# Cross-attention, two layers: pieces of the last output projection moved around the gram products

## The chip, the cores and the metric

One core of a Trainium2 chip runs the whole program. The metric is the device time of one execution in microseconds (us). The kernel before was timed in three runs; the median is compared.

## What is computed

Two cross-attention layers, one after the other, on x of shape (8, 512, 640) with a context of 77 rows of 1024, of which the last 4 are "ip" tokens and 73 are text. 20 heads of 32.

```python
# layer 0: text and ip attention, added
q = heads(x @ Wq.T); out = attend(q, text K, V) + attend(q, ip K, V)
x = out @ Wo.T + bo + x

# layer 1
q = heads(x @ W_q)
probs_t = softmax(q k_t / sqrt(32))                  # text, 73 keys
text_out = probs_t v_t
qsem = l2norm(probs_t @ text_ehs)                    # its norm: through the gram matrix of the context
fused = q k_ip / sqrt(32) + 0.5 * (qsem . l2norm(ip_ehs))
ip_out = (softmax(fused) * spatial_mask) v_ip        # 4 keys
x = (text_out + ip_out) @ W_out + b_out + x
```

## The kernel before, in words

`context_block` first makes keys, values and the gram matrix of each context. `attention_block` then goes through 16 items of work, m = 0 to 15 (8 batches in layer 0, then the same 8 in layer 1), in a software pipeline: `schedule` calls `half(n, par, cur, prev, nxt)` on each engine, and in half n the queries of m = n are projected while the attention of m = n - 1 is finished and its output projected. A half has 10 slots. The last half, n = 16, has `cur` None: no queries are left, and TensorE has only what remains of m = 15. This document speaks of that last half, "the tail".

The work of one m is cut into 5 groups of 4 heads (g = 0 to 4), and each group into two units (unit i = 2g or 2g + 1). A unit of layer 1 goes through these steps, each engine doing its own in a fixed order that the slots set:

- `scores` (L1179, TensorE) into `s_ps`; `softmax_front` (L1031, VectorE); `exponentials` (L986, L993, ScalarE: one copy and 8 pairs of an exponential and a read of the sum); `key_sums_inverse` (L1053, VectorE); `normalise` (L815, GpSimd). The unit of a scores step is a pair of row tiles.
- `transposes` (L1202, TensorE): 8 transposes of two heads into the two banks of `t_ps`; ScalarE copies both banks to `pT` (L966, semaphore `t_copied`). The unit is here a pair of heads. `pT` has two buffers, for even and odd groups.
- `gram_product(..., hh)` (L1218, TensorE), one per head hh = 0 and 1: 4 matmuls (the trace shows 8 rows for them) of the copied head with the gram matrix `gm`, into the first bank of `t_ps` (hh = 0) or into `g_ps` (hh = 1). hh = 0 waits for `t_copied` of the unit. hh = 1 waits until VectorE has read `g_ps` of the unit before.
- `context_product(..., hh)` (L1065, VectorE) multiplies the bank by `e` into `prod`.
- per group, after both units: `copy_dot` (L1003, ScalarE), `context_norm` (L1074, L1076, VectorE), `ip_logits` (L823, L826, L832, GpSimd: a power of -0.5, a product, a sum), `ip_front` (L1081, L1083, VectorE), an exponential (L955, ScalarE), `ip_back` (L1089, L1091, L1094, L1100 and the transpose L1106, VectorE). SyncE then puts the transposed ip probabilities below the text ones in `pT` with four small DMAs (`place_ip`, L792, semaphore `ip_in`).
- `values_product` (L1237, TensorE), called pv below: 4 matmuls of probabilities by values into `o_ps`; it waits for `ip_in` of its group. ScalarE copies the result to the high half of `o_hl` (L1007), VectorE makes the low half (L1019, semaphore `o_lo`).

The waits in the code that bind two of these across engines in the tail:

```python
                # ScalarE, before the copy of unit 2g into pT
                        if layer == 1 and hp == 0 and not (isinstance(m, int) and m == B and g < 2):
                            act.wait_ge(pv_ready, G * m + g - 1)
                # TensorE, transposes of unit i
                if layer == 1 and not first(m - B, i):
                    pe.wait_ge(prod_done, 20 * (m - B) + 2 * i - 1)
                # TensorE, gram_product with hh == 1
                    pe.wait_ge(prod_done, 20 * r + 2 * i)
```

In the tail, VectorE's order is, slot by slot: slot 0: product (6,0), low half of group 1, reciprocal, `ip_front` of group 2; slot 1: `ip_back` of group 2, products (6,1) and (7,0); slot 2: product (7,1), norm of group 3, product (8,0), low half of group 2, `ip_front` of group 3; slot 3: `ip_back` of group 3, products (8,1) and (9,0); slot 4: product (9,1), norm of group 4, low half of group 3, `ip_front` of group 4; slot 5: `ip_back` of group 4; slot 6: low half of group 4, then five additions of bias and residual (L1157), each followed by a store of 256 KB. Here (i,hh) is the product of unit i, head hh, and the same pair names the gram product that it reads.

The output projection of m = 15 sits in five PSUM banks, one for each 128 output rows c = 0 to 4 (`tail_banks`: the two of `proj_ps`, the two of `s_ps`, and the first of `t_ps`, the last one free only after the last gram products). A piece (c, ks) adds the contraction chunks ks to bank c: 3 matmuls of 128x512 for each k (L1260). Chunk k can be added once the low half of group k is made. 75 such matmuls in all; the last 15 (k = 4) follow the pv of group 4. The table `TAIL` says which pieces stand in which slot; `project_tail` issues them.

Of the kernel before, what the change touches and what calls it, by code (L numbers as in the profile page):

```python
# [579 lines left out]
def attention_block(nc, xs, split_weights, bias, keys, values, mask, values_ip, gram, wq_hl, wo_hl, x_hl):  # L580
# [7 lines left out]
    with ExitStack() as ctx:  # L588
# [100 lines left out]
        def s_unit(*a):  # L689
            return of(*a, lag=1, count=2 * G)  # L690

        def t_unit(*a):
            return of(*a, lag=4, count=2 * G)

        def pv_unit(*a):
            return of(*a, lag=PV_LAG[0], count=G, stride=2, layers=(0,)) or ip_pv_unit(*a)
# [17 lines left out]
        def first(m, i=0):  # L714

            return isinstance(m, int) and m == 0 and i == 0
# [29 lines left out]
        def store_out(sp, m, par, c, layer, source=None):  # L746
# [8 lines left out]
        tail_res = [x_hl[:, 0, c, :].bitcast(F32) for c in range(KC)]  # L755
        tail_outs = [e[:, c, 0:S] for c in range(KC)]

        TAIL = {0: [(0, [0])], 1: [(0, [1]), (1, [0, 1])], 2: [(2, [0, 1])], 3: [(0, [2]), (1, [2]), (2, [2]), (3, [0, 1, 2])],
                4: [(4, [0, 1, 2])], 5: [(0, [3]), (1, [3]), (2, [3]), (3, [3]), (4, [3])]}

        def load_w1(sp, i, c):

# [400 lines left out]
        def _(pe):  # L1163
# [41 lines left out]
            def gram_product(m, mp, i, layer, hh):  # L1205
                g, hp = divmod(i, 2)
                r = m - B
                c = 20 * r + 2 * i + hh
                if hh == 0:
                    pe.wait_ge(t_copied, 10 * m + i + 1)  # L1210
                    if i == 0:
                        pe.wait_ge(gm_in[mp], 8 * PARTS * (r - mp) + 16 * PARTS)
                if hh == 1 and not first(r, i):

                    pe.wait_ge(prod_done, 20 * r + 2 * i)
                buf = pT[(mp * G + g) % 2]
                for t in range(NT):
                    mm = nc.tensor.matmul(g_bank[hh][:, t, :], buf[0:WIN, 2 * hp + hh, t * P:(t + 1) * P], gm[0:WIN, mp, :],  # L1218
                                          start=(t == 0), stop=(t == NT - 1), skip_group_check=True)
                mm.then_inc(g_ready, 1)  # L1220

            def values_product(m, mp, g, layer):
                pe.wait_ge(t_copied, 10 * m + 2 * g + 2)
                if g == 0:
                    pe.wait_ge(val_in, values_count(m, layer))
                if layer == 1:
                    if g == 0:
                        pe.wait_ge(valip_in, 16 * (m - B + 1))
                    pe.wait_ge(ip_in, 16 * (P // BLK) * (G * (m - B) + g + 1))
                if not first(m, g):  # L1230

                    pe.wait_ge(o_lo, G * m + g)
                buf = pT[(mp * G + g) % 2]
                rows = (WIN, WIN_IP)[layer]
                for h in range(HG):
                    at = g * P + h * D
                    mm = nc.tensor.matmul(o_ps[h * D:(h + 1) * D, :], val[0:rows, at:at + D], buf[0:rows, h, :],  # L1237
                                          start=True, stop=True, tile_position=(0, h * D))
                mm.then_inc(pv_ready, 1)

            def project_tail(n, par, parts):
                for c, ks in parts:

                    pe.wait_ge(o_lo, G * (n - 1) + ks[-1] + 1)
                    if ks[0] == 0:
                        pe.wait_ge(w1_in[c], 32)

                        if c < 2:
                            pe.wait_ge(y_out, G * (n - 1))
                        elif c < 4:  # L1250
                            pe.wait_ge(exp_done, 10 * n)
                        else:
                            pe.wait_ge(t_copied, 10 * n)
                            pe.wait_ge(prod_done, 20 * B)
                    project(tail_banks[c], wo_hl, o_hl[1 - par], c, ks)

            def project(bank, w, rhs, c, ks, k_of=KC):
                for k in ks:
                    for a, b in PASSES:
                        mm = nc.tensor.matmul(bank, w[:, a, k, c * P:(c + 1) * P], rhs[:, b, k, :],  # L1260
                                              start=(k == 0 and a == b == 0), stop=(k == k_of - 1 and a == 1))
                return mm
# [13 lines left out]
            def output_bank(n, prev, c, last_k):  # L1276
                pe.wait_ge(o_lo, G * (n - 1) + last_k + 1)
                if c < 2:
                    pe.wait_ge(q_lo, G * n + G + c - 1)
                else:  # L1280
                    pe.wait_ge(y_out, G * (n - 1) + c - 1)
                if prev == 1:
                    pe.wait_ge(w1_in[c], 32)

            def half(n, par, cur, prev, nxt):
                has_cur, has_prev, more = cur is not None, prev is not None, nxt is not None
                for slot in range(SLOTS):
                    a = (n, par, cur, prev, slot)
                    pu = pv_unit(*a)
                    if pu and pu[3] == 0:  # L1290
                        values_product(*pu)
                    tu = t_unit(*a)
                    gu = tu if tu and tu[3] == 1 else None
                    su = s_unit(*a)
                    q = slot < G and has_cur
                    late_scores = su and su[2] == 0 and q
                    early_scores = su and not late_scores and su[3] == 1
                    if early_scores:
                        scores(*su)
                    if tu:  # L1300
                        transposes(*tu)
                    if su and not late_scores and not early_scores:
                        scores(*su)
                    if pu and pu[3] == 1:
                        values_product(*pu)
                    if q:
                        bank = proj_ps[slot % 2][:]
                        query_bank(n, slot, has_prev)
                        project(bank, wq_hl, x_hl, slot, range(1))
                        if late_scores:  # L1310
                            scores(*su)
                        project(bank, wq_hl, x_hl, slot, range(1, 3))
                        if gu:
                            gram_product(*gu, 0)
                        project(bank, wq_hl, x_hl, slot, range(3, KC - 1))
                        if slot == 0 and not first(n):
                            pe.wait_ge(x_lo, KC * n)
                        project(bank, wq_hl, x_hl, slot, range(KC - 1, KC)).then_inc(qp_ready, 1)
                        if gu:
                            gram_product(*gu, 1)  # L1320
                    elif has_cur and has_prev:
                        o_of = o_hl[1 - par]
                        c = slot - G
                        out_bank = lambda c: proj_ps[(G + c) % 2][:]
                        split = prev == 1 and c < 2
                        output_bank(n, prev, c, KC - 2 if split else KC - 1)
                        project(out_bank(c), wo_hl, o_of, c, range(3))
                        if gu:
                            gram_product(*gu, 0)
                        project(out_bank(c), wo_hl, o_of, c, range(3, KC - 1))  # L1330
                        if not split:
                            project(out_bank(c), wo_hl, o_of, c, range(KC - 1, KC)).then_inc(op_ready, 1)
                        elif c == 1:
                            pe.wait_ge(o_lo, G * n)
                            for d in range(2):
                                project(out_bank(d), wo_hl, o_of, d, range(KC - 1, KC)).then_inc(op_ready, 1)
                        if gu:
                            gram_product(*gu, 1)
                    else:
                        if gu:  # L1340
                            gram_product(*gu, 0)
                        if not has_cur:
                            project_tail(n, par, TAIL.get(slot, []))
                        if gu:
                            gram_product(*gu, 1)
                        if not has_cur and slot == G + 1:
                            pe.wait_ge(o_lo, G * n)
                            for c in range(KC):
                                project(tail_banks[c], wo_hl, o_hl[1 - par], c, [KC - 1]).then_inc(op_ready, 1)
# [35 lines left out]
```

## Time and profile before

| | |
|---|---|
| median of 3 runs | 1281.21 us (1279.53 to 1282.85) |
| the profiled execution's own time | 1280.84 us |
| its span, first to last instruction | 1279.1 us |
| mean granted TensorE clock | 0.991 of full |
| TensorE busy | 1238.4 us, 97% |
| VectorE, ScalarE, GpSimd busy | 58%, 49%, 35% |

The profile is read from the general to the particular: the page's engine row first, then the tail: the chain of waits that ended last, the timeline of the instructions, the row of SyncE, and windows with the granted clock. 1 in the clock column is 2.4 GHz, 0.5 is 1.2 GHz.

### The profile page before, as it was taken

The numbers are of one execution on the slowest core, as the hardware profiler recorded it, in microseconds if no ns is written. First come the engines' busy times: TensorE is split into PE (matmuls) and PEld (weight loads), VectorE is DVE, ScalarE is ACT, GpSimd is POOL, SyncE is SP. The second block draws the span as 40 slices with busy tenths as digits, with TensorE's granted clock in tenths as the row PEclk, the third lists the DMA queues.
The fourth block names the chain that finished last, engine by engine and source line by source line (L and its number), as shares of the span: only waits on it lengthen the run. The fifth ranks groups of instructions, "written<-read, shape, count | busy, mean of one in ns | idle before, by whom it ended". The sixth has DMA issues, their size and how long they took to land.

```text
span 1279.1 us, 23614 instructions
## 1 busy us (share of the span) xinstructions
PE 1238.4 (97%) x7742; PEld 1032.3 (81%) x7742; DVE 744.4 (58%) x1363; ACT 630.7 (49%) x2013; POOL 445.8 (35%) x391
## 2 busy tenths in 40 slices
PE   8999988999999999999999999999999999999986
PEld 8999976787777777777788888888888888888864
DVE  4334457666666666665446666666666666666653
ACT  4323425444444444444655655555665555656530
POOL 1200014333241423323244443544435444454331
PEclk9999999999999999999999999999999999999997
DMA  6788622232231313235233231312213122130111
GB/s 235 251 299 301 236 50 50 71 91 87 58 104 46 114 44 99 70 116 154 71 120 92 56 90 42 89 27 74 73 43 89 31 77 67 49 98 22 58 61 43
DMA packets 105354, 123.08 MB, mean 96 GB/s; under 512 B 43579, under 2 KB 69163, under 8 KB 104975
## 3 DMA queue, kind: packets, MB, share of 16 engines
q1 hardware_dynamic: 101551, 104.80, 27.4%
q0 software_dynamic: 3680, 16.78, 3.8%
q8 instruction: 61, 1.00, 0.3%
q14 instruction: 62, 0.51, 0.1%
HBM read 82.95 MB, written 37.26 MB: 94 GB/s over the span
## 4 chain that ended last, share of the span: by engine, by line
PE 77%; DVE 3%; ACT 3%; issue 2%; POOL 1%; SPq 0%; DMA 0%; DVEq 0%; ACTq 0%; POOLq 0%
PE a_proj_ps L1260 40%; PE a_t_ps L1202 10%; PE a_s_ps L1179 10%; PE a_o_ps L1237 6%; PE a_t_ps L1218 5%; PE a_g_ps L1218 4%; ACT a_e L993 2%; PE a_s_ps L1260 1%; ACT a_pT L966 1%; DVE a_o_hl L1019 1%; DVE a_prod L1065 1%; DVE a_row_max L1031 0%; PE a_t_ps L1260 0%; DMA a_pT<-a_pipT 0%; DVE a_q_hl L1137 0%
## 5 line engine op out<-in xcount | busy, mean ns | idle before, releaser
L815 POOL TENSOR_TENSOR a_e<-a_e,a_den 128x616 f32<-128x616 f32 (+1 forms) x160 | 191.3, 1195 | 588.3 <-DVE a_den L1053 588.3
L1260 PE MATMUL a_proj_ps<-x_hl,wq_hl 128*128 128x512 f32 x1200 | 306.4, 400 | 3.2 <-PEq L123 3.2
L1260 PE MATMUL a_proj_ps<-a_o_hl,wo_hl 128*128 128x512 f32 x1155 | 297.6, 402 | 5.6 <-DVE a_o_hl L1019 5.6
L1260 PEld LDWEIGHTS a_proj_ps<-x_hl,wq_hl 128*128 128x128 f32 x1200 | 217.9, 189 | 61.5 <-issue 16.9
L1260 PEld LDWEIGHTS a_proj_ps<-a_o_hl,wo_hl 128*128 128x128 f32 x1155 | 210.7, 190 | 61.4 <-issue 12.6
L966 ACT ACTIVATE a_pT<-a_t_ps 96x1024 f32<-96x1024 f32 x160 | 163.5, 1022 | 154.6 <-PE a_t_ps L1202 90.2
L993 ACT ACTIVATE a_e<-a_s_ps,a_row_max 128x73 f32<-128x73 f32 x640 | 194.2, 337 | 0.0
L1179 PE MATMUL a_s_ps<-a_key_bd,a_q_hl 128*128 128x308 f32 x960 | 174.6, 317 | 5.0 <-issue 2.7
L1202 PEld LDWEIGHTS a_t_ps<-a_ident,a_e 128*96 128x96 f32 x1280 | 141.7, 126 | 41.0 <-issue 30.2
L1202 PE MATMUL a_t_ps<-a_ident,a_e 128*96 128x128 f32 x1280 | 167.4, 274 | 2.1 <-ACT a_pT L966 2.1
L1179 PEld LDWEIGHTS a_s_ps<-a_key_bd,a_q_hl 128*128 128x128 f32 x960 | 139.0, 189 | 12.9 <-issue 7.5
L993 ACT ACTIVATION_READ_ACCUMULATOR a_e<-a_s_ps,a_row_max 128x1 f32 x640 | 142.8, 223 | 0.0
L823 POOL TENSOR_TENSOR a_rnorm<-a_norm,a_neg_half 128x16 f32<-128x16 f32 x40 | 116.4, 2911 | 64.5 <-DVE a_norm L1076 63.9
L1065 DVE TENSOR_TENSOR a_prod<-a_t_ps,a_e 128x308 f32<-128x308 f32 x80 | 38.3, 479 | 156.3 <-PE a_t_ps L1218 156.3
L975 ACT ACTIVATE a_e<-a_e 128x616 f32<-128x616 f32 x80 | 57.5, 719 | 130.5 <-DVE a_e L1035 130.5
L1033 DVE TENSOR_REDUCE a_row_max<-a_s_ps 128x8 f32<-128x616 f32 x80 | 63.8, 797 | 79.3 <-PE a_s_ps L1179 79.1
L807 POOL TENSOR_TENSOR x_hl<-a_xraw,x_hl 128x512 fp32r<-128x512 f32 x75 | 96.2, 1283 | 0.0
L1237 PE MATMUL a_o_ps<-a_pT,a_val 96*32 96x512 f32 (+1 forms) x640 | 86.1, 610 | 9.9 <-issue 6.2
L1218 PEld LDWEIGHTS a_t_ps<-a_gm,a_pT 96*128 96x128 f32 x640 | 84.2, 192 | 14.3 <-ACT a_pT L966 8.0
L1218 PEld LDWEIGHTS a_g_ps<-a_gm,a_pT 96*128 96x128 f32 x640 | 84.4, 192 | 6.9
L1218 PE MATMUL a_t_ps<-a_gm,a_pT 96*128 96x96 f32 x640 | 83.1, 273 | 5.7 <-ACT a_pT L966 5.7
L1041 DVE TENSOR_REDUCE a_den<-a_e 128x8 f32<-128x616 f32 x80 | 63.6, 795 | 40.1 <-ACT a_e L975 40.1
(103 smaller groups left out, 1333.1 us busy)
## 6 DMA issues: line engine op xcount, KB each, us to landing
a_res<-xT SPq DMA_DIRECT2D x40, 256.0 KB, 3.0
x1T<-a_outs SPq DMA_DIRECT2D x40, 256.0 KB, 3.1
a_xraw<-x1T SPq DMA_DIRECT2D x40, 256.0 KB, 2.8
a_xraw<-xT SPq DMA_DIRECT2D x35, 256.0 KB, 2.8
a_res<-x1T SPq DMA_DIRECT2D x35, 256.0 KB, 3.2
outT<-a_outs SPq DMA_DIRECT2D x35, 256.0 KB, 3.1
keys<-kst SPq DMA_DIRECT2D x20, 308.0 KB, 3.5
a_key_bd<-keys SPq DMA_DIRECT2D x320, 19.2 KB, 2.2
```

The source lines that it names most:

```text
L807: nc.gpsimd.tensor_tensor(x_hl[:, 1, k, :], xraw[(par * KC + k) % 2][:], x_hl[:, 0, k, :].bitcast(F32), ALU.subtract).then_inc(x_lo, 1)
L815: nc.gpsimd.tensor_tensor(v, v, r.unsqueeze(3).to_broadcast([P, 2, HG, keys_of(layer)]), ALU.mult).then_inc(prob_done, 1)
L823: nc.gpsimd.tensor_tensor(rnorm[:], norm2[:], neg_half[:], ALU.pow).then_inc(rnorm_done, 1)
L966: nc.scalar.activation(buf[0:WIN, 2 * hp:2 * hp + 2, :], t_ps[0:WIN], ACT.Copy).then_inc(t_copied, 1)
L993: ex = nc.scalar.activation(e_v[g][:, 2 * tp + b, h, 0:L_TEXT], s_ps[:, b, h * L:h * L + L_TEXT], ACT.Exp, bias=row_max[:, k:k + 1], accum ...
L1033: nc.vector.tensor_reduce(mx, src, AX.X, ALU.max).then_inc(max_done, 1)
L1041: nc.vector.tensor_reduce(den[:, 0, :].rearrange("p (t h) -> p t h", h=HG), pair_view((m, mp, i, layer)), AX.X, ALU.add).then_inc(den_done, 1)
L1179: mm = nc.tensor.matmul(s_ps[:, b, 0:GL], q_hl[:, a, g, t * P:(t + 1) * P], key_bd[:, w, g, :], start=(a == w == 0), stop=(a == 1))
L1202: mm = nc.tensor.transpose(t_ps[0:WIN, hh, t * P:(t + 1) * P], e[:, g, at:at + WIN], ident[:])
L1218: mm = nc.tensor.matmul(g_bank[hh][:, t, :], buf[0:WIN, 2 * hp + hh, t * P:(t + 1) * P], gm[0:WIN, mp, :], start=(t == 0), stop=(t == NT - ...
L1237: mm = nc.tensor.matmul(o_ps[h * D:(h + 1) * D, :], val[0:rows, at:at + D], buf[0:rows, h, :], start=True, stop=True, tile_position=(0, h ...
L1260: mm = nc.tensor.matmul(bank, w[:, a, k, c * P:(c + 1) * P], rhs[:, b, k, :], start=(k == 0 and a == b == 0), stop=(k == k_of - 1 and a == 1))
```

## The change

It touches the tail alone (n = 16), and there the order of TensorE's instructions. Before, a slot's pieces stood between the two gram products of the unit. Now the pieces of slots 0 to 3 stand ahead of both (`TAIL_FIRST`, smaller ones), the two gram products follow each other, and the rest of the pieces comes in slots 4 and 5, behind the last gram product (`TAIL_LAST`). No instruction is added or removed. All other engines keep their order.

```diff
-        TAIL = {0: [(0, [0])], 1: [(0, [1]), (1, [0, 1])], 2: [(2, [0, 1])], 3: [(0, [2]), (1, [2]), (2, [2]), (3, [0, 1, 2])],
-                4: [(4, [0, 1, 2])], 5: [(0, [3]), (1, [3]), (2, [3]), (3, [3]), (4, [3])]}
+        TAIL_FIRST = {0: [(0, [0])], 1: [(0, [1]), (1, [0])], 2: [(1, [1]), (2, [0])], 3: [(2, [1]), (3, [0])]}
+        TAIL_LAST = {4: [(3, [1]), (0, [2]), (1, [2]), (2, [2]), (3, [2]), (4, [0, 1, 2])],
+                     5: [(0, [3]), (1, [3]), (2, [3]), (3, [3]), (4, [3])]}
...
-                        if gu:
-                            gram_product(*gu, 0)
                         if not has_cur:
-                            project_tail(n, par, TAIL.get(slot, []))
-                        if gu:
-                            gram_product(*gu, 1)
+                            project_tail(n, par, TAIL_FIRST.get(slot, []))
+                        for hh in range(2 if gu else 0):
+                            gram_product(*gu, hh)
+                        if not has_cur:
+                            project_tail(n, par, TAIL_LAST.get(slot, []))
```

TensorE, slots 1 and 2 of the tail. Before (L1218 is a gram product, `a_t_ps` for head 0 and `a_g_ps` for head 1; L1202 the transposes of the next unit, L1237 the pv of group 2, L1260 projection matmuls):

```order
 L1202 MATMUL a_t_ps<-a_ident,a_e 96x128 x8
 L1218 MATMUL a_t_ps<-a_gm,a_pT 128x96 x4
 L1260 MATMUL a_proj_ps<-a_o_hl,wo_hl 128x512 x9
 L1218 MATMUL a_g_ps<-a_gm,a_pT 128x96 x4
 L1202 MATMUL a_t_ps<-a_ident,a_e 96x128 x8
 L1237 MATMUL a_o_ps<-a_pT,a_val 32x512 x4
 L1218 MATMUL a_t_ps<-a_gm,a_pT 128x96 x4
 L1260 MATMUL a_s_ps<-a_o_hl,wo_hl 128x512 x6
 L1218 MATMUL a_g_ps<-a_gm,a_pT 128x96 x4
```

The same place now (the lines of the file are one higher, L1219 for L1218 and so on):

```order
 L1203 MATMUL a_t_ps<-a_ident,a_e 96x128 x8
 L1261 MATMUL a_proj_ps<-a_o_hl,wo_hl 128x512 x6
 L1219 MATMUL a_t_ps<-a_gm,a_pT 128x96 x4
 L1219 MATMUL a_g_ps<-a_gm,a_pT 128x96 x4
 L1203 MATMUL a_t_ps<-a_ident,a_e 96x128 x8
 L1238 MATMUL a_o_ps<-a_pT,a_val 32x512 x4
 L1261 MATMUL a_proj_ps<-a_o_hl,wo_hl 128x512 x3
 L1261 MATMUL a_s_ps<-a_o_hl,wo_hl 128x512 x3
 L1219 MATMUL a_t_ps<-a_gm,a_pT 128x96 x4
 L1219 MATMUL a_g_ps<-a_gm,a_pT 128x96 x4
```

The 9 and the 6 projection matmuls between the two gram products are gone from there; 6 and 6 stand ahead of them.

TensorE, slots 3 to 5 of the tail, up to the pv of group 4. Before:

```order
 L1202 MATMUL a_t_ps<-a_ident,a_e 96x128 x8
 L1218 MATMUL a_t_ps<-a_gm,a_pT 128x96 x4
 L1260 MATMUL a_proj_ps<-a_o_hl,wo_hl 128x512 x6
 L1260 MATMUL a_s_ps<-a_o_hl,wo_hl 128x512 x12
 L1218 MATMUL a_g_ps<-a_gm,a_pT 128x96 x4
 L1237 MATMUL a_o_ps<-a_pT,a_val 32x512 x4
 L1260 MATMUL a_t_ps<-a_o_hl,wo_hl 128x512 x9
 L1260 MATMUL a_proj_ps<-a_o_hl,wo_hl 128x512 x6
 L1260 MATMUL a_s_ps<-a_o_hl,wo_hl 128x512 x6
 L1260 MATMUL a_t_ps<-a_o_hl,wo_hl 128x512 x3
 L1237 MATMUL a_o_ps<-a_pT,a_val 32x512 x4
```

Now:

```order
 L1203 MATMUL a_t_ps<-a_ident,a_e 96x128 x8
 L1261 MATMUL a_s_ps<-a_o_hl,wo_hl 128x512 x6
 L1219 MATMUL a_t_ps<-a_gm,a_pT 128x96 x4
 L1219 MATMUL a_g_ps<-a_gm,a_pT 128x96 x4
 L1238 MATMUL a_o_ps<-a_pT,a_val 32x512 x4
 L1261 MATMUL a_s_ps<-a_o_hl,wo_hl 128x512 x3
 L1261 MATMUL a_proj_ps<-a_o_hl,wo_hl 128x512 x6
 L1261 MATMUL a_s_ps<-a_o_hl,wo_hl 128x512 x6
 L1261 MATMUL a_t_ps<-a_o_hl,wo_hl 128x512 x9
 L1261 MATMUL a_proj_ps<-a_o_hl,wo_hl 128x512 x6
 L1261 MATMUL a_s_ps<-a_o_hl,wo_hl 128x512 x6
 L1261 MATMUL a_t_ps<-a_o_hl,wo_hl 128x512 x3
```

The 18 matmuls between the last unit's gram products are gone from there; 6 stand ahead of the pair, and between the pv of group 3 and that of group 4 stand now 39 in place of 24.

## Rows read from the trace of the kernel before

**Rows 1.** Granted clock and span of the core, and the page's engine row.

```profile
core 0: 1279.1 us, clock 0.991
...
PE 1238.4 (97%) x7742; PEld 1032.3 (81%) x7742; DVE 744.4 (58%) x1363; ACT 630.7 (49%) x2013; POOL 445.8 (35%) x391
```

**Rows 2.** The chain that ended last, in the tail: start us, duration us, what.

```profile
1232.74 1.13 PE a_t_ps L1218 x8
1233.87 3.36 PE a_proj_ps L1260 x9
1237.23 1.19 PE a_g_ps L1218 x8
1238.41 0.88 PE a_t_ps L1202 x8
...
1249.45 2.73 PE a_s_ps L1260 x12
1252.18 0.87 PE a_g_ps L1218 x8
...
1259.71 6.16 issue
1265.88 1.97 PE a_o_ps L1237 x8
...
1269.24 2.93 PE a_proj_ps L1260 x6
...
1274.73 1.04 PE a_t_ps L1260 x3
...
1275.80 0.75 DVE a_e L1157
```

**Rows 3.** Timeline, slots 0 and 1: start us, us, engine, line, operation.

```profile
1231.68 1.00 ACT L966 ACTIVATE a_pT<-a_t_ps 96x1024 f32<-96x1024 f32 x1
...
1232.82 0.71 DVE L1106 STREAM_TRANSPOSE a_pipT<-a_pip 128x512 f32<-128x512 f32 x1
1233.46 0.44 DVE L1065 TENSOR_TENSOR a_prod<-a_g_ps,a_e 128x308 f32<-128x308 f32 x1
```

**Rows 4.** Timeline, slots 2 and 3.

```profile
1238.45 0.48 DVE L1065 TENSOR_TENSOR a_prod<-a_g_ps,a_e 128x308 f32<-128x308 f32 x1 [4.07 <-PE a_g_ps L1218]
...
1239.22 1.06 PE L1237 MATMUL a_o_ps<-a_pT,a_val 100*32 100x512 f32 x8
...
1240.41 1.02 ACT L966 ACTIVATE a_pT<-a_t_ps 96x1024 f32<-96x1024 f32 x1 [1.18 <-PE a_o_ps L1237]
...
1241.49 1.13 PE L1218 MATMUL a_t_ps<-a_gm,a_pT 96*128 96x96 f32 x8 [1.20 <-ACT a_pT L966]
...
1243.05 0.68 DVE L1019 TENSOR_TENSOR a_o_hl<-a_o_ps,a_o_hl 128x512 fp32r<-128x512 f32 x1
...
1244.34 0.22 DVE L1081 TENSOR_REDUCE a_ip_max<-a_logit 128x16 f32<-128x64 f32 x1 [0.60 <-POOL a_logit L832]
...
1246.15 0.71 DVE L1106 STREAM_TRANSPOSE a_pipT<-a_pip 128x512 f32<-128x512 f32 x1
1246.79 0.44 DVE L1065 TENSOR_TENSOR a_prod<-a_g_ps,a_e 128x308 f32<-128x308 f32 x1
```

**Rows 5.** Timeline, group 4's last transpose and its four ip DMAs on SyncE.

```profile
1260.79 0.71 DVE L1106 STREAM_TRANSPOSE a_pipT<-a_pip 128x512 f32<-128x512 f32 x1
...
1261.53 2.68 SPq L792 DMA_DIRECT2D a_pT<-a_pipT  x4
```

**Rows 6.** Windows: busy time of each engine, then granted clock, DMA share, GB/s.

```profile
1234.50:1234.75 0.25, 0.25 (x2) 0.25 (x1) 0.00 (x0) 0.00 (x0) 0.00 (x0) 0.50 0.00 0
1237.75:1238.00 0.25, 0.25 (x4) 0.25 (x4) 0.00 (x0) 0.00 (x0) 0.00 (x0) 0.95 0.00 0
...
1261.75:1262.00 0.25, 0.00 (x0) 0.00 (x0) 0.00 (x0) 0.00 (x0) 0.00 (x0) 0.50 0.00 0
...
1275.25:1275.50 0.25, 0.25 (x2) 0.04 (x1) 0.25 (x1) 0.00 (x0) 0.00 (x0) 0.85 1.03 393
```

## The prediction, made before the changed kernel was run

> **What bounds the kernel now.** The page first: TensorE is busy 97% of the span at a mean clock of 0.991 [rows 1]. Up to the last half batch it is the bound and the change leaves it alone. So I read only the tail, from about 1225 us on, in four views. In the chain that ended last [rows 2] one sees that the end hangs on a single late event: the second gram product of unit 9, over at 1253.05. From it to the pv of group 4 at 1265.88 go 12.83 us: two VectorE steps, the GpSimd power, ip softmax, transpose, four DMAs. The chain names this hole only at its end, as 6.16 us of "issue": TensorE ran out of matmuls at 1259.71 and waited for the DMAs. From that pv on everything is serial: pv 1.97, then 1.39 until the first of the last 15 matmuls at 1269.24, these until 1275.77, the last addition until 1276.55, and 2.55 for the last store and the end of the span. The second thing to see in [rows 2] is what stands ahead of the late event: 18 projection matmuls between unit 9's two gram products, of which the last 12 take 2.73 us (0.2275 each), and 9 between those of unit 7, 3.36 us. In the timeline [rows 3, 4] one sees what each VectorE and ScalarE step waited for, and in the windows [rows 6] the clock: it falls to half twice in the tail, from about 1234.4 to 1237.8, and from about 1261.7 to 1275.3, which takes in the whole last stretch. A matmul of 512 columns there costs 6.53 / 15 = 0.435 us, a pv 1.97 in place of 1.06 [rows 2, 4].
>
> **The change, part by part.** TensorE's matmuls stay 75 in the tail; only their places move. "(i,hh)" is the gram or VectorE product of unit i, head hh.
>
> Slot 0: 3 matmuls go into a gap of TensorE and (6,1) comes 0.7 us earlier. This gains nothing: VectorE reads it at 1233.46, behind the ip softmax of group 2, and ScalarE copies unit 7 at 1231.68, behind the same softmax [rows 3]. Slot 1: the 6 matmuls ahead of (7,0) fit into the gap before 1232.74. (7,0) stays. (7,1) now stands right behind it, but g_ps is free only when VectorE's product (6,1) ends, 1233.46 + 0.44 = 1233.90 [rows 3]. With 0.05 for the semaphore and 1.13 as for (7,0) it is over at 1235.1 in place of 1237.23 + 1.19 = 1238.4: 3.3 us earlier, mostly the 3.36 us of the 9 matmuls. The norm chain of group 3, which began with the product at 1238.45 and reached ip_front at 1244.34 [rows 4], is then ready 3.3 earlier, at about 1241.0.
>
> Slot 2, a new wait. The pv of group 2 needs the ip DMAs. Group 2's transpose ends at 1232.82 + 0.71 = 1233.53 [rows 3] and does not move. The only row where TensorE really waited for such DMAs is group 4's: transpose over at 1261.50, pv at 1265.88, lag 4.38 us, 2.68 of it the issue on SyncE [rows 2, 5]. So pv of group 2 is at 1237.9, against 1239.22, and TensorE, done with the transposes of unit 8 near 1235.7 (full clock) or 1236.4 (my estimate at half), stands 1.5 to 2.2 us. Behind it in the queue are 6 matmuls and (8,0); ScalarE's copy of unit 8 also waits for this pv (1240.41, 1.19 behind it [rows 4]), so that comes to 1239.1. (8,0) then starts when the 6 matmuls are done: 1237.9 + 1.0 + 6 x 0.2275 = 1240.3 at full clock, 1237.9 + 1.97 + 6 x 0.435 = 1242.5 at half. I take the middle, 1241.4, which is where it was (1241.49 [rows 4]): the wait for the DMAs eats what slots 1 and 2 won. (8,1) follows at once. VectorE does product (8,0) to 1243.05 and the low half of group 2 to 1243.7 and can then begin ip_front, in place of 1244.34: 0.6 us gained. Transpose of group 3 over at 1246.86 - 0.6 = 1246.2, product (8,1) over at 1247.23 - 0.6 = 1246.6 [rows 4].
>
> Slot 3, the main term. Transposes of unit 9 and 6 matmuls fit before the copy of unit 9, (9,0) runs at about 1245.5 to 1246.4, and (9,1) waits for product (8,1), not for 18 matmuls: 1246.65 + 1.13 = 1247.8, against 1253.05. 5.3 us earlier. The chain of 12.83 us behind it would put the ip values of group 4 at 1260.6.
>
> Slots 4 and 5, what is late next. TensorE has now 39 matmuls in place of 24 between the last two pv, and all queue behind the pv of group 3, which waits for its own DMAs: 1246.2 + 4.38 = 1250.6. TensorE stands there some 3 us. From there 1.0 + 39 x 0.2275 = 9.87 us at full clock: 1260.5, the same as the chain. At half clock a matmul costs 0.2075 more. The bounds are none of it at half (1260.5) and all of it (1250.6 + 1.97 + 39 x 0.435 = 1269.5). I take a stretch at half as long as the first one of [rows 6], 3.4 us, in which half the work is lost, 1.7 us, since that is the row where matmuls followed each other without a hole after a gap, as here: 1262.2. So TensorE, not the chain, sets the pv of group 4: 1262.2 against 1265.88, 3.7 us gained.
>
> The Trainium skill's page "TensorE: Matmul & The Clock Gate", section "HAM oscillation — how this bites in real kernels", says that bursts of matmuls with a DMA wait before each start at the half clock every time. By it each of the two new waits buys slow matmuls, and it speaks against this change; with all of the 39 at half the pv of group 4 would come 3.6 us later than before, not 3.7 earlier.
>
> The end. The hole of 6.16 us before the pv of group 4 is gone, TensorE comes to it out of 39 matmuls, and only the wait of 1.39 us for the two halves of o is left, of a length at which the clock held in slot 2 before (TensorE idle 1.20 us [rows 4]). So I take full clock: pv 1.06 in place of 1.97, a gain of 0.9. The 15 matmuls take 3.41 us, and then VectorE's five additions of 0.75 us [rows 2] set the pace: 0.9 to the first (3 x 0.2275 and 0.2 of drain, as in the 7.3), 5 x 0.78 for all, 4.8 us, in place of 1276.55 - 1269.24 = 7.3. A gain of 2.5. The stores (the DMA queues moved 393 GB/s in [rows 6], 0.67 us for 256 KB) keep up, so 2.55 us stay.
>
> Sum: 3.7 + 0.9 + 2.5 = 7.1 us. The profiled execution took 1280.84 us (span 1279.1 and 1.74 around it), so 1273.7; it lies 0.37 below the median of the runs, so 1274.1 against that. I say 1274.0, 0.56% less. About 0.3% (3.8 us) is what a measurement of this kernel can tell from no change.
>
> **Rivals.**
> (a) Full clock throughout. (8,0) at 1240.3, ip_front at 1242.6, transpose of group 3 over at 1245.1, (9,1) over at 1246.7, pv of group 4 at 1259.5: 2.7 us less than forecast, 1271.3. For it: the gap before slot 1's gram products may no longer lead to a fall. Against: TensorE's holes of 1.5 to 3 us in slots 2 and 4.
> (b) The clock is at half again in the last stretch, through the low stretch being placed later. Then the 0.9 and 2.5 are not won: 1277.4. For it: after 1261.7 the clock stayed low for 13.6 us although TensorE worked twice in them [rows 6]. Against: before that it had stood 6 us.
> (c) The gram products won in slots 1 and 2 bring nothing at all, since the DMA wait takes it back. (9,1) then starts behind product (8,1) at 1247.23, pv of group 3 at 1251.2, group 4's 0.6 later: 1274.7. It counts with the forecast, and shows that slot 3 carries it.
> (d) Slower. The clock stays at half from slot 2 to the end. (8,0) at 1242.5 and group 3's chain 1.1 later, pv of group 3 at 1251.7, all 39 matmuls at half: pv of group 4 at 1270.6, and the end at half as before (1276.55 - 1265.88 + 2.55 = 13.2), 1283.8 + 1.74: 1285.6, against the median 1286.0. It decides from 26 of the 39 matmuls at half on (5.4 us of slack by 0.2075). This is where the page's rule leads if every burst stays cold. Against it: in [rows 6] the clock rose at 1237.8 while matmuls ran without a hole, and 39 in a row are more than stood there.
> (e) The new order doesn't reach the end: the DMAs of group 3, or something else on SyncE or VectorE, are late by as much as the 18 matmuls were, and the time stays at 1281. Nothing in the rows does this; SyncE has only place_ip in the tail.
>
> **How the numbers follow.** Forecast with (c) 0.62, (a) 0.15, (b) 0.15, (d) 0.04, (e) 0.04. Faster by over 0.3% means below 1277.4: the forecast, (a) and half of (b), 0.85. Same: the rest of (b), and (e), 0.11. Slower: (d), 0.04. The range goes from (a) less what the runs scatter below their median (1.7, cut to 1.3), 1270.0, to (b) and 1.1 of scatter, 1278.5.
>
> **What would show it.** Right: the second gram product of unit 9 over near 1248; VectorE's product (6,1) the releaser of (7,1), and (8,1) that of (9,1); TensorE standing 1.5 to 2 us before the pv of group 2 and about 3 before that of group 3; nearly no hole before the pv of group 4; clock 1.0 in the last 15 matmuls, additions 0.78 apart. Wrong: a hole before the pv of group 4 with a late GpSimd power, so that the chain still binds; last matmuls 0.435 apart; or (9,1) late behind the ip softmax of group 3 by more than 2 us.

## The result, and the profile after

The changed kernel takes 1272.51 us (median of 5 runs, 1271.22 to 1275.63), the kernel before 1281.21 (5 runs, 1279.53 to 1282.85): ratio 0.9943, 95% interval 0.9927 to 0.9958. By the ratio that is 7.3 us less, between 5.4 and 9.4; the two medians lie 8.7 us apart. 7.1 were forecast, and with them 1274.0 us.

The page and the view of the core give, against [rows 1]:

```profile
core 0: 1269.5 us, clock 0.996
...
PE 1235.3 (97%) x7742; PEld 1029.4 (81%) x7742; DVE 744.0 (59%) x1363; ACT 630.4 (50%) x2013; POOL 445.9 (35%) x391
```

The two spans differ by 9.6 us, more than the change made. A zero that both kernels share is the start of the pv of group 1, ahead of which nothing was changed: 1224.68 us before, 1222.05 now. So 2.63 us of the difference lie in front of the tail, where TensorE was at half clock in two stretches (169.5 to 172.5 and 668 to 671 us are within them) in the profiled execution before, and in none now. From that zero to the end of the span it is 54.4 us before and 47.5 now: 6.9 us. I call this "the tail" below, and times in it are told from the zero.

The chain that ended last, in the tail (as [rows 2]: start, duration, what):

```profile
1231.34 1.44 PE a_g_ps L1219 x8
1232.78 1.71 PE a_t_ps L1203 x8
1234.48 0.81 issue
1235.30 1.94 PE a_o_ps L1238 x8
1237.23 1.58 PE a_proj_ps L1261 x3
...
1239.57 0.87 PE a_t_ps L1219 x8
...
1244.46 1.07 PE a_g_ps L1219 x8
1245.53 2.83 issue
1248.36 1.29 PE a_o_ps L1238 x8
...
1259.36 0.68 PE a_t_ps L1261 x3
1260.04 1.04 PE a_o_ps L1238 x8
...
1262.48 1.65 PE a_proj_ps L1261 x6
...
1265.49 0.69 PE a_t_ps L1261 x3
```

The 6.16 us hole before the pv of group 4 is gone. In its place are two smaller ones, 0.81 before the pv of group 2 and 2.83 before that of group 3, both waits for ip DMAs. The 15 matmuls of the last stretch take 3.70 us (1262.48 to 1266.18), not 6.53.

The timeline, as [rows 3, 4, 5]:

```profile
1222.05 1.06 PE L1238 MATMUL a_o_ps<-a_pT,a_val 100*32 100x512 f32 x8
...
1230.84 0.44 DVE L1066 TENSOR_TENSOR a_prod<-a_g_ps,a_e 128x308 f32<-128x308 f32 x1
...
1231.34 1.20 PEld L1219 LDWEIGHTS a_g_ps<-a_gm,a_pT 96*128 96x128 f32 x8 [0.25 <-DVE a_prod L1066]
...
1243.27 0.71 DVE L1107 STREAM_TRANSPOSE a_pipT<-a_pip 128x512 f32<-128x512 f32 x1
...
1243.91 0.44 DVE L1066 TENSOR_TENSOR a_prod<-a_g_ps,a_e 128x308 f32<-128x308 f32 x1
1244.40 1.13 PE L1219 MATMUL a_g_ps<-a_gm,a_pT 96*128 96x96 f32 x8
...
1253.28 0.71 DVE L1107 STREAM_TRANSPOSE a_pipT<-a_pip 128x512 f32<-128x512 f32 x1
```

(7,1) and (9,1) now start 0.05 us behind the end of VectorE's product of the unit before (1230.84 + 0.44, 1243.91 + 0.44). At (9,1) two ways meet: the chain above comes to it over TensorE's own queue, which has no hole from the pv of group 2 on, and (9,1) starts 0.98 us behind (9,0) (1243.42 in the timeline) where (8,1) starts 0.87 behind (8,0). So product (8,1) holds it back by 0.1 us only. The transpose of group 4 ends at 1253.99; its DMAs, at the lag of 4.38 us that [rows 2, 5] gave, were in at 1258.4, and the pv began at 1260.0. So it is TensorE's queue that sets this pv, 1.6 us behind the ip chain.

Windows with the granted clock (the third number from the end):

```profile
1231.75:1232.00 0.25, 0.25 (x5) 0.25 (x3) 0.02 (x1) 0.00 (x0) 0.00 (x0) 1.00 0.00 0
1232.25:1232.50 0.25, 0.25 (x3) 0.25 (x3) 0.00 (x0) 0.00 (x0) 0.00 (x0) 0.50 0.14 16
1238.50:1238.75 0.25, 0.25 (x2) 0.15 (x2) 0.00 (x0) 0.25 (x1) 0.17 (x1) 0.50 0.00 0
1239.00:1239.25 0.25, 0.25 (x3) 0.21 (x2) 0.00 (x0) 0.00 (x0) 0.00 (x0) 1.00 0.00 0
...
1249.25:1249.50 0.25, 0.25 (x4) 0.00 (x0) 0.00 (x0) 0.00 (x0) 0.25 (x1) 0.50 0.00 0
1252.25:1252.50 0.25, 0.25 (x2) 0.20 (x1) 0.22 (x1) 0.00 (x0) 0.00 (x0) 0.52 0.00 0
...
1262.50:1266.25 3.75, 3.67 (x15) 2.72 (x15) 2.77 (x5) 0.00 (x0) 0.00 (x0) 1.00 0.29 111
```

Two stretches at half clock (1.2 GHz): from about 1232.0 to 1238.8, with the hole of 0.81 us in it, and from about 1249.1 to 1252.5, right behind the hole of 2.83. The last 15 matmuls are at full clock.

### The profile page after: what moved, and what is told of

Its sections match the earlier page's. It is cut to its first block, busy times and chain, and to the rows that moved or that the text cites. A ratio compares the mean times of both kernels' runs of the same rounds, so it can differ in the third digit from the quotient of the medians.

```text
span 1269.5 us, 23614 instructions
## 1 busy us (share of the span) xinstructions
PE 1235.3 (97%) x7742; PEld 1029.4 (81%) x7742; DVE 744.0 (59%) x1363; ACT 630.4 (50%) x2013; POOL 445.9 (35%) x391
## 3 DMA queue, kind: packets, MB, share of 16 engines
q1 hardware_dynamic: 101551, 104.80, 27.1%
## 4 chain that ended last, share of the span: by engine, by line
PE 75%; DVE 4%; ACT 3%; issue 2%; DMA 1%; POOL 1%; SPq 0%; DVEq 0%; ACTq 0%; POOLq 0%
PE a_proj_ps L1261 39%; PE a_t_ps L1203 10%; PE a_s_ps L1180 10%; PE a_o_ps L1238 6%; PE a_t_ps L1219 5%; PE a_g_ps L1219 4%; ACT a_e L994 2%; DMA x1T<-a_outs 1%; PE a_s_ps L1261 1%; DVE a_o_hl L1020 1%; DVE a_prod L1066 1%; POOL x_hl L808 0%; DVE a_e L1036 0%; POOL a_e L816 0%; DVE a_row_max L1034 0%
## 5 line engine op out<-in xcount | busy, mean ns | idle before, releaser
L1219 PEld LDWEIGHTS a_t_ps<-a_gm,a_pT 96*128 96x128 f32 x640 | 83.7, 191 | 9.1 <-ACT a_pT L967 2.8
L1219 PEld LDWEIGHTS a_g_ps<-a_gm,a_pT 96*128 96x128 f32 x640 | 83.9, 192 | 6.7 <-DVE a_prod L1066 0.2
L1219 PE MATMUL a_t_ps<-a_gm,a_pT 96*128 96x96 f32 x640 | 82.5, 272 | 1.8 <-ACT a_pT L967 1.8
```

## The experiments

Twelve kernels ran. All tails are those of one profiled execution each; times are medians of all runs, ratios are against the kernel before, timed in the same batch of runs. "(9,1)" is the end of unit 9's second gram product, "pv 4" the start of the pv of group 4, "last" the time from there to the end of the span.

```
kernel                        (9,1)   pv 4   last   tail    time us   ratio (95%)
before                        28.37  41.20  13.17  54.37   1281.21
changed                       23.48  37.92   9.54  47.46   1272.51   0.9943 (0.9927-0.9958)
e1 slot 3 only                25.61  39.59   9.55  49.14   1275.24   0.9957 (0.9943-0.9971)
e2 slots 0-2 only             25.78  38.59  12.71  51.30   1278.13   0.9985 (0.9973-0.9998)
e3 before, last hole filled   29.73  42.50  11.10  53.60   1276.76   0.9981 (0.9965-0.9997)
e4 changed, pv 3 hole filled  23.28  36.17   9.55  45.72   1271.97   0.9934 (0.9916-0.9951)
g1 before, 3 holes filled     28.64  41.46  10.99  52.45   1276.00   0.9962 (0.9948-0.9977)
g2 changed, holes filled      21.85  34.70   9.55  44.25   1269.68   0.9919 (0.9902-0.9936)
g3 slot 2 pieces before pv    22.72  35.61   9.55  45.16   1269.93   0.9928 (0.9907-0.9949)
f1 12 pieces before pv 3      23.42  36.21  10.85  47.06   1273.58   0.9943 (0.9926-0.9960)
h0 before, all filled         27.06  39.87   9.56  49.43   1274.34   0.9949 (0.9931-0.9967)
h1 slot 3 only, filled        23.63  36.43   9.53  45.96   1271.66   0.9928 (0.9912-0.9944)
h2 slots 0-2 only, filled     25.73  38.53   9.54  48.07   1274.97   0.9955 (0.9937-0.9972)
h3 g2 and two DMA queues      21.30  34.09   9.56  43.65   1270.01   0.9914 (0.9898-0.9930)
```

"pv 4" less "(9,1)" is 12.8 to 12.9 in before, e2, e3, e4, g1, g2, g3, h0, h1, h2, h3 and f1: there the ip chain sets the pv of group 4, or both meet. It is 14.4 in the changed kernel and 14.0 in e1: there TensorE's 39 matmuls do. "last" is 9.55 at full clock, 13.17 at half.

How far two traces can be compared is seen where TensorE's order is the same. The kernel before and e3 are the same up to the wait for the pv of group 4, and yet (9,1) is over at 28.37 and at 29.73: the half clock of slot 1 was shorter in the one (9.7 to 13.1) than in the other (7.6 to 14.4). The changed kernel, e4 and f1 are the same up to unit 9's second gram product and give 23.48, 23.28 and 23.42. Where the clock stays full the steps repeat: g1 and h0, with the same order of real work, start (8,0) at 15.51 both. So a difference of tails of up to 1.4 us says little where the clock was low.

### Half of the change

e1 puts slots 0 to 2 back, e2 slot 3:

```diff
 # e1
+        TAIL_MID = {0: [(0, [0])], 1: [(0, [1]), (1, [0, 1])], 2: [(2, [0, 1])]}     # between the gram products
+        TAIL_FIRST = {3: [(3, [0])]}                                                 # TAIL_LAST as changed
 # e2
+        TAIL_FIRST = {0: [(0, [0])], 1: [(0, [1]), (1, [0])], 2: [(1, [1]), (2, [0])], 3: [(2, [1])]}
+        TAIL_MID = {3: [(0, [2]), (1, [2]), (2, [2]), (3, [0, 1, 2])]}
+        TAIL_LAST = {4: [(4, [0, 1, 2])], 5: [(0, [3]), (1, [3]), (2, [3]), (3, [3]), (4, [3])]}
```

> Slots 0 to 2 of the tail as before the change, slot 3 and after as changed (3 matmuls ahead of unit 9's two gram products, 39 behind). My theory: the second gram product of unit 9 is freed by VectorE's product (8,1), which slots 0 to 2 move by only 0.6 us, so this keeps nearly all of the gain: from the pv of group 1 to the end of the span 48.1 us (changed kernel 47.5, kernel before 54.4), time 1273 to 1275 us. Rival, each removed matmul counts alike (18 of 33 of the 7.0 us): 50.6 us and 1277.4 us.

> Slots 0 to 2 as changed, slot 3 with 18 matmuls between unit 9's two gram products as before. My theory: the time is won back by the waits for the ip DMAs and the second gram product of unit 9 comes at most 0.6 us earlier; the hole of about 6 us before the pv of group 4 and the half clock behind it stay: tail 53.8 to 54.4 us, time 1280.6 us. Rival, each removed matmul counts alike (15 of 33): tail 51.2 us, 1278.0 us.

e1: tail 49.1, ratio 0.9957, 5.5 us less than before (3.7 to 7.3). e2: tail 51.3, ratio 0.9985, 1.9 us less (0.3 to 3.5). Most of the gain is slot 3's, but e2 missed my figure in both measures and met the rival's in one, the tail. The reason that I gave for e1 did not hold either: product (8,1) was over at 1249.05 there and (9,1) started at 1249.68, directly behind (9,0), which had waited for ScalarE's copy of unit 9 until 1248.71. The clock blurs both: e1 was at half from 7.6 to 14.4 in the tail, before from 9.7 to 13.1, so its pv of group 2 came 1.4 us late; e2 was at half from 9.5 to 12.9, the changed kernel from 10.0 to 16.8. So the question had to be put again without the clock.

### The clock alone

Spare matmuls are put into TensorE's holes. They write the bank that the next pv overwrites, once VectorE has read it, and the output stays the same:

```diff
+            def keep_warm(n, par, pu, count):
+                if count:
+                    pe.wait_ge(o_lo, G * pu[0] + pu[2])
+                for _ in range(count):
+                    nc.tensor.matmul(o_ps[:], wo_hl[:, 0, 0, 0:P], o_hl[1 - par][:, 0, 0, :], start=True, stop=True)
...
+                    if not has_cur:
+                        keep_warm(n, par, pu, WARM.get(slot, 0))     # e3: {6: 24} on the kernel before, e4: {4: 12}
                     if pu and pu[3] == 1:
                         values_product(*pu)
```

> The kernel before with 24 spare matmuls of 128x512 put into the hole of 6.16 us ahead of the pv of group 4 (into the bank that this pv overwrites, so the output is the same); nothing else moves. It prices the clock term alone. My theory: they take 5.5 us, the clock stays full, pv 1.06 in place of 1.97 and the last stretch 4.8 in place of 7.3: 3.4 us less, tail 51.0 us, time 1277.8 us. Rival, the gain of the change lies in the order alone and the last stretch is not set by the clock: tail 54.4 us and 1281.2 us.

> The changed kernel with 12 spare matmuls in the hole of 2.83 us ahead of the pv of group 3 (into the bank that this pv overwrites). My theory: the fall of the clock behind that hole makes the 39 matmuls 1.6 us late, so TensorE and not the ip chain sets the pv of group 4; with full clock both meet, tail 45.9 us, time about 1270.9 us. Rival, the ip chain of 12.8 us sets that pv anyway: no change, tail 47.5 us, 1272.5 us.

e3 is half a success: 2.4 us less (0.4 to 4.5), where 3.4 were expected and 0 by the rival. In the traces the tail is only 0.8 us shorter (53.6; 51.0 expected): "last" is 2.1 shorter, but pv 4 came 1.3 later, behind a longer half clock in slot 1, and this execution, 1280.86 us, was the slowest of e3's 12. Timeline of TensorE, then windows:

```profile
1261.69 5.60 PE L1263 MATMUL a_o_ps<-a_o_hl,wo_hl 128*128 128x512 f32 x24
1267.96 1.07 PE L1239 MATMUL a_o_ps<-a_pT,a_val 100*32 100x512 f32 x8 [0.67 <-issue]
```

```profile
1266.00:1270.00 4.00, 2.36 (x14) 0.94 (x12) 0.29 (x1) 0.60 (x1) 0.00 (x0) 1.00 0.06 9
1271.00:1273.50 2.50, 2.50 (x7) 1.93 (x6) 0.93 (x2) 0.00 (x0) 0.00 (x0) 0.50 0.00 0
```

The pv now takes 1.07, but the holes that are left, 0.67 before it and 1.43 behind it, let the clock fall once more in the middle of the last stretch: "last" is 11.1. This is not the same in every execution: of the 12 runs of e3, four with a mean clock of 0.993 took 1280.4 to 1280.9 us and two with 0.999 took 1272.8.

e4 came out in its profile as the theory has it: no half clock behind the pv of group 3, pv of group 4 at 36.2 in place of 37.9, 12.9 behind (9,1), tail 45.7 against 45.9 expected. Its ratio, 0.9934, lies on the right side of the changed kernel's 0.9943, but the intervals overlap. That TensorE and not the chain was the bound in the changed kernel stands by the profile alone; at full clock the two meet.

g1 and g2 filled more holes (g1: 8 in slot 1, 3 in slot 3, 24 ahead of the pv of group 4; g2: 5 in slot 1, 6 and 12 ahead of the pv of groups 2 and 3):

> The kernel before with spare matmuls in three holes of TensorE (8 in slot 1 ahead of unit 7's first gram product, 3 in slot 3 ahead of unit 9's, 24 ahead of the pv of group 4), into the bank that the next pv overwrites. With the next one it takes the clock out of the comparison. My theory: no half clock in the tail; slot 1's 9 matmuls cost 2.05 in place of 3.36 us and the last stretch 9.55 in place of 13.2: tail about 49 us, time about 1276 us. Rival, the holes and not the clock make the time: tail 54 us, 1279 us.

> The changed kernel with spare matmuls in its holes (5 in slot 1 ahead of unit 7's gram products, 6 ahead of the pv of group 2, 12 ahead of that of group 3). My theory: no half clock in the tail; the pv of group 2 and 6 matmuls behind it at full clock bring unit 8's gram products 1 to 2 us earlier, so the tail is 44.5 us and the time about 1270 us; against the kernel before with its holes filled 4.5 us remain, which is the order's own part of the gain. Rival, the gain is the clock alone: both filled kernels take the same.

g1's time was as expected (1276.0), its profile was not: half clock from 16.4 to 19.8 and again in the last stretch, tail 52.5. It had left the hole in slot 2 open; h0 below fills that too and has no such fall. g2 met its figures: no half clock up to the last matmul, tail 44.25 (44.5 expected). These rows of g2's chain show TensorE without a hole of more than 0.02 us from the spare matmuls (L1263) to the pv of group 4:

```profile
1244.72 2.78 PE a_o_ps L1263 x12
1247.50 0.02 issue
1247.51 1.06 PE a_o_ps L1239 x8
...
1256.96 0.68 PE a_t_ps L1268 x3
1257.64 1.04 PE a_o_ps L1239 x8
```

### The order alone

h0 is the kernel before with all four holes filled (slot 2's with 5 matmuls of 384 columns into `g_ps`, after VectorE's product of unit 7). h1 and h2 are e1 and e2 with their holes filled. Together with g2 they split the order's own gain.

> The kernel before with all four holes of TensorE in the tail filled by spare matmuls: 8 in slot 1, 5 of 384 columns in slot 2 ahead of unit 8's first gram product (into g_ps, after VectorE has read it), 3 in slot 3, 24 ahead of the pv of group 4. First of three kernels that split the order's own gain by slots, the clock left out. My theory: no half clock up to the pv of group 4, second gram product of unit 9 over 26.6 us after the pv of group 1, tail 49.0 us. Rival, clock stays low somewhere all the same: tail over 51 us.

> Slots 0 to 2 as before, slot 3 and after as changed, holes filled with spare matmuls (8, 5 of 384 columns, 12 ahead of the pv of group 3). My theory: the second gram product of unit 9 over at 22.1, tail 44.5 us, so slot 3 alone makes 4.5 us at full clock. Rival, every removed matmul counts alike: 46.4 us.

> Slots 0 to 2 as changed, slot 3 as before, holes filled with spare matmuls (5 in slot 1, 6 ahead of the pv of group 2, 24 ahead of that of group 4). My theory: the second gram product of unit 9 over at 26.0, tail 48.4 us, so slots 0 to 2 alone make 0.6 us at full clock. Rival, every removed matmul counts alike: 46.8 us.

h0: no half clock, (9,1) at 27.1 (26.6 expected), tail 49.4 (49.0). The order alone is worth h0 less g2: 49.43 - 44.25 = 5.2 us. Timed, the ratios of the two (0.9949 and 0.9919) lie 3.8 us apart, and their intervals overlap by a little, so the timed runs agree with the sign and leave the size open. Slots 0 to 2 alone, h0 less h2: 1.4 us; expected were 0.6, by the rival 2.2. Slot 3 on top of them, h2 less g2: 3.8 us; by the expected figures 4.1 (48.4 less 44.3), by the rival's 2.5. h1 is blurred: its clock was at half from 3.4 to 6.8, ahead of the spare matmuls, and its pv of group 2 came 0.7 us late (13.94); with that taken off its tail is 45.3, 0.8 over my 44.5. Then slots 0 to 2 on top of slot 3 bring about 1.0, not 1.4: the shares depend on the order of taking them. So both theories of the shares were off, and the runs show why slots 0 to 2 are worth more than I had counted. TensorE in h0, slots 2 and 3:

```profile
1239.95 1.13 PE L1221 MATMUL a_t_ps<-a_gm,a_pT 96*128 96x96 f32 x8
1240.87 1.63 PE L1269 MATMUL a_s_ps<-a_o_hl,wo_hl 128*128 128x512 f32 x6
1242.34 1.03 PE L1221 MATMUL a_g_ps<-a_gm,a_pT 96*128 96x96 f32 x8
1243.20 1.04 PE L1205 MATMUL a_t_ps<-a_ident,a_e 128*96 128x128 f32 x8
...
1245.35 1.13 PE L1221 MATMUL a_t_ps<-a_gm,a_pT 96*128 96x96 f32 x8 [0.41 <-ACT a_pT L969]
```

and in h2:

```profile
1240.79 1.03 PE L1221 MATMUL a_t_ps<-a_gm,a_pT 96*128 96x96 f32 x8
1241.66 1.06 PE L1221 MATMUL a_g_ps<-a_gm,a_pT 96*128 96x96 f32 x8
1242.55 1.04 PE L1205 MATMUL a_t_ps<-a_ident,a_e 128*96 128x128 f32 x8
...
1244.70 1.13 PE L1221 MATMUL a_t_ps<-a_gm,a_pT 96*128 96x96 f32 x8 [0.41 <-ACT a_pT L969]
```

From unit 8's first gram product to unit 9's it is 5.40 us in h0 and 3.91 in h2. The 6 matmuls between unit 8's two gram products (1.4 us) also stood ahead of the transposes of unit 9, whose copy by ScalarE releases (9,0). I had followed only the way over VectorE's ip_front, which these slots move by 0.4 us (transpose of group 3 over at 20.27 in h2, 20.65 in h0). It is the same way in h1, and it is why h1 missed: product (8,1) is over at 1243.37 there, and (9,1) starts 0.63 us later, behind (9,0) and ScalarE's copy:

```profile
1243.03 1.13 PE L1221 MATMUL a_t_ps<-a_gm,a_pT 96*128 96x96 f32 x8 [0.41 <-ACT a_pT L969]
1244.00 1.06 PE L1221 MATMUL a_g_ps<-a_gm,a_pT 96*128 96x96 f32 x8
```

The timed ratios of h0 (0.9949) and h2 (0.9955) don't tell these two apart; their intervals are +-0.0018, some 2.3 us. The split rests on the profiles, one execution of each.

### Can more be had

g3 moves slot 2's 6 pieces ahead of the pv of group 2 and has e4's 12 spare matmuls; f1 moves 12 real ones ahead of the pv of group 3; h3 is g2 with half of the tail's ip DMAs issued by ScalarE.

```diff
 # g3
+        TAIL_PRE = {2: [(1, [1]), (2, [0])]}                       # ahead of the pv
 # f1
+        TAIL_PRE = {4: [(3, [1]), (0, [2]), (1, [2]), (2, [2])]}
 # h3, SyncE and ScalarE
-                            place_ip(sp, *ip)
+                            place_ip(sp, *ip, quarters=range(2))
...
+                    if not has_cur and (w := ip_unit(*a)):
+                        place_ip(act, *w, queue=nc.scalar, quarters=range(2, 4))
```

> The changed kernel with slot 2's 6 projection matmuls ahead of the pv of group 2, in its wait for the ip DMAs, in place of behind it, and 12 spare matmuls ahead of the pv of group 3. My theory: unit 8's first gram product follows ScalarE's copy, 1 us earlier than in the changed kernel, and all behind it too, tail 44.7 us, time 1270 us or a little under. Rival: VectorE's order (product, low half of group 2, ip_front) sets group 3's chain, and nothing beyond the 12 spare matmuls' 1.7 us is won: tail 45.7 us.

> The changed kernel with 12 of the 39 projection matmuls ahead of the pv of group 3, in its hole, in place of behind it; no spare ones. My theory: the pv of group 4 comes 1.6 us earlier, set by the ip chain, but TensorE has only 27 matmuls behind the pv of group 3, stands some 2.5 us before that of group 4, and the clock falls for the last stretch, which gives 3.6 us back: tail 49.4 us, time 1274.5 us, slower than the changed kernel. Rival: a hole of 2.5 us there does not lower the clock: tail 45.8 us, time 1271 us.

> The changed kernel with its holes filled (5, 6 and 12 spare matmuls) and with two of the four ip DMAs of each group of the tail issued by ScalarE in place of SyncE. My theory: 2.7 of the 4.4 us between the transpose and the pv are the issue of four DMAs one after the other on one queue, so each pv that waits for them comes 1.3 us earlier, tail 42.3 to 43.0 us against 44.3 with one queue, time about 1268 us. Rival, the landing and not the issue makes the wait: tail 44.3 us, 1269.7 us.

g3: tail 45.2, between the two; the pv of group 2 came at 14.2, a microsecond late, since the 6 matmuls ran at half clock (10.1 to 13.5) and no longer fitted the wait. f1: ratio as the changed kernel's, tail 47.1 (49.4 expected, 45.8 by the rival). Its pv of group 4 came 1.7 us earlier, as the theory had it, but the trade cost 1.3 us and not 3.6. Chain, then windows:

```profile
1257.74 0.68 PE a_t_ps L1261 x3
1258.42 2.59 issue
1261.01 1.10 PE a_o_ps L1238 x8
...
1263.51 2.93 PE a_proj_ps L1261 x6
```

```profile
1263.25:1266.00 2.75, 2.49 (x6) 2.01 (x7) 0.95 (x2) 0.00 (x0) 0.00 (x0) 0.50 0.00 0
```

The hole of 2.59 us came, and the clock fell, but only for the first 6 of the last 15 matmuls. The expectation had taken the whole stretch.

h3: tail 43.7 (42.3 to 43.0 expected, 44.3 by the rival). The timeline of its first group of ip DMAs:

```profile
1229.92 0.71 DVE L1111 STREAM_TRANSPOSE a_pipT<-a_pip 128x512 f32<-128x512 f32 x1
...
1230.66 1.34 SPq L795 DMA_DIRECT2D a_pT<-a_pipT  x2
1230.66 2.18 ACTq L795 DMA_DIRECT2D a_pT<-a_pipT  x2
...
1234.45 1.07 PE L1242 MATMUL a_o_ps<-a_pT,a_val 100*32 100x512 f32 x8
```

SyncE issues its two in 1.34 us, ScalarE takes 2.18, so the issue ends at 1232.84, not 1232.0, and the lag from transpose to pv falls from 4.38 to 3.82. In both cases the pv starts 1.6 to 1.7 us behind the last issue. So the issue is a part of the wait, as the theory says. ScalarE's 2.18 is not two equal halves. The first is long, and in the next group its two take 1.44 together, near SyncE's 1.32:

```profile
1230.66 1.48 ACTq L795 DMA_DIRECT2D a_pT<-a_pipT  x1
...
1241.54 1.44 ACTq L795 DMA_DIRECT2D a_pT<-a_pipT  x2
```

That this gave nothing more lies with TensorE. In groups 3 and 4 its spare matmuls and its 39 matmuls run up to the pv without a hole (the pv of group 3 starts 2.8 us behind the last issue, that of group 4 2.9), and even before the pv of group 2 the spare ones end only 0.01 us ahead of it. So h3 prices the second queue at one pv alone, 0.56 us; what it would bring with fewer spare matmuls was not run. Its ratio, 0.9914, isn't told apart from g2's 0.9919. g2 and h3 have the lowest ratios of all that ran; g2's interval (0.9902 to 0.9936) overlaps the changed kernel's (0.9927 to 0.9958) at its edge, so that it beats it is likely and not settled; by the profiles it is 3.2 us shorter.

## Why the prediction was right, and where not

The forecast against the profile, in us of the profile before (the times after have 2.63 added):

```
step                              forecast   measured
(7,1) over                         1235.1     1235.41
pv of group 2                      1237.9     1237.93
(8,0) starts                       1241.4     1242.2
transpose of group 3 over          1246.2     1246.61
(9,1) over                         1247.8     1248.16
pv of group 3                      1250.6     1250.99
pv of group 4                      1262.2     1262.6
last addition over                 1269.45    1269.59
```

- **The bound.** That the late (9,1) set the end before, and that taking the 18 matmuls from in front of it gives the largest part, is shown in the traces: 3.8 of 5.2 us at full clock by h2 and g2.
- **The new waits.** Both came where named. The lag of 4.38 us, read off the one row where TensorE had waited for it, held to 0.01 us for the pv of groups 2 and 3 (8.87 to 13.25 and 21.93 to 26.31 in the tail). The hole before group 2's was 0.81 us, not 1.5 to 2.2, since the transposes of unit 8 and a part of (7,1) were at half clock and filled it.
- **What is late next.** TensorE's 39 matmuls and not the chain: shown by e4, where full clock took the pv of group 4 from 14.4 to 12.9 us behind (9,1) and 1.7 us off the tail; forecast was 1.7 for the stretch at half. The length of that stretch, 3.4 us, was picked between wide bounds, and that this execution had just that (1249.1 to 1252.5) is in part luck: the half clock of slot 2 ran from 10.0 to 16.8 here, and from 15.0 to 18.5 in e4 and 14.2 to 17.7 in f1, whose order is the same up to there.
- **The clock at the end.** 0.9 + 2.5 were forecast for it. "last" fell from 13.17 to 9.54, 3.6 us; the additions follow each other at 0.69 us and not 0.78. Filled holes take 4.9 us off the kernel before (h0) and 3.2 off the changed one (g2). So of the 6.9 us between the profiles 5.2 are the order and 1.7 the net of the clock: 3.6 won at the end, 1.9 given back ahead of it, in slots 2 and 4.
- **The step that missed** is "the wait for the DMAs eats what slots 1 and 2 won", with 0.6 us left for them. At full clock slots 0 to 2 bring 1.4 with slot 3 as before (h0 less h2) and about 1.0 with it changed (h1, corrected, less g2), on a way that the prediction didn't follow: transposes of unit 9, its copy, (9,0). In the sum this was covered by luck of the clock: it was at half for 6.8 us around slot 2, (8,0) came 0.8 us later than forecast, and group 3's transpose was over only 0.25 us earlier than before (1246.61 for 1246.86), where 0.6 were counted.
- **The rivals.** (d), slower with the clock low to the end, did not come. The Trainium skill's page "TensorE: Matmul & The Clock Gate", section "HAM oscillation — how this bites in real kernels", says that bursts with a DMA wait before each start at the half clock every time; its waits are of about 3 to 5 us. This trace agrees in part: behind the 2.83 us hole the pv began at full clock (1.00 still at 1248.75 to 1249.00), then it was at half to 1252.5, and at full for the rest of the 39. (b), a fall in the last stretch, is what e3 and f1 show after 0.67 and 2.59 us holes, for a part of the stretch. (c), nothing won in slots 1 and 2, was near in this execution (0.25 us), but by the half clock more than by the DMA wait: with the clock full, in g2, group 3's transpose is over at 20.29 in the tail, here at 21.93. (a), full clock throughout, is g2, made by hand: (8,0) at 15.7 and (9,1) over at 21.8 in the tail, where (a) has 15.6 and 22.0, and 1269.7 us against the 1271.3 that was worked out.

What stays open: how much of each kernel's gain in the timed runs is the clock's place in that execution. Only one execution of each has a trace. And h0 and the changed kernel are not told apart by their ratios (0.9949 and 0.9943): in the timed runs filling the holes of the old order brought about as much as the new order did, while their tails are 49.4 and 47.5.

## What to carry to other kernels

Where a serial chain over several engines ends the kernel, look for filler work between the steps that feed it, and put it behind the last of them; then count what queues behind the next wait, since the filler itself may become the bound. A hole in TensorE's work has two prices, its length and the clock behind it: filled with matmuls that compute nothing, the holes of the kernel before gave 4.9 us of its tail back (h0), and in the timed runs nearly as much as the change (0.9949 and 0.9943). When such small gains are compared, set the zero behind the unchanged part and take the clock out in both kernels before giving shares to the edits.

## What the runs showed of the hardware beside this

- The scatter between executions of one kernel goes with its mean granted clock. In the batch of e1 to e4 the kernel before took 1282.4 to 1283.6 us in the three runs at 0.990, and 1276.1 and 1276.4 in the two at 0.995.
- The clock fell after holes as short as 0.67 and 1.43 us with a pv between them (e3), though not after 0.71 and 1.43 in h0, and kept full through a hole of 2.59 until two microseconds behind it (f1). Where it falls differs between executions of the same order of instructions (before and e3, the changed kernel and e4).
- Issuing one of these small DMAs holds SyncE's queue for about 0.66 us, and ScalarE's for about as long (1.44 for two), but for the first one there, which took 1.48 (h3).
